# Moving five of the first scan's sixteen state-times-C products from VectorE to GpSimd, with a longer lead for the drives

### Which function is being tuned?

```python
u = jax.nn.silu(xc + conv_b[None, :, None])
x_dbl = jnp.einsum('ke,bel->bkl', x_proj_w, u)
dt_lo, Bm, Cm = x_dbl[:, :DR], x_dbl[:, DR:DR + DS], x_dbl[:, DR + DS:]
delta = jax.nn.softplus(jnp.einsum('er,brl->bel', dt_proj_w, dt_lo) + dt_proj_b[None, :, None])
A = -jnp.exp(A_log)

def step(state, xs):
    d_t, B_t, C_t, u_t = xs
    dA = jnp.exp(d_t[..., None] * A)
    state = state * dA + (d_t * u_t)[..., None] * B_t[:, None, :]
    y_t = jnp.einsum('ben,bn->be', state, C_t)
    return (state, y_t)
...
y = y + D[None, :, None] * u
y = y * jax.nn.silu(z)
return jnp.swapaxes(y, 1, 2)
```

### Which lines change?

In steps 1, 4, 7, 10 and 13 of the first half's scan GpSimd makes the read instead of VectorE, queued behind the drive two steps on. The drives of the first half get a third buffer, which lies in the memory of `acc_sb` (not in use yet), and no longer wait for a read; the drive of step i waits only until states 0 to i-3 are done, so that it may run two steps ahead of the state. B's rows get a fourth buffer in the memory of `x_norm`. Reads now also wait for the read before them, because two engines make them. The loads of B's rows are issued one step earlier.

```diff
@@ -48,6 +48,8 @@
 EARLY_ROUTES = 2
 LOG_CAP = 60.0
 FOLD_RAW = 5
+POOL_READS = (1, 4, 7, 10, 13)
+DRIVE_LEAD = 2
 I32 = mybir.dt.int32
 BLOCKS = HT * TOP1 // P + E1 - 1
 PAIRS = (BLOCKS + 1) // 2
@@ -211,6 +213,13 @@
                 assert PIECE <= EH * HT
             w_split.append(tuple(pair))
 
+        top[0] = region_of["acc_sb"]
+        drive.append(place("drive2", [P, EH, HT]))
+        assert top[0] <= region_of["logits"]
+        top[0] = region_of["x_norm"]
+        b_rows.append(place("b_rows3", [P, HT]))
+        assert top[0] <= region_of["xt_hi0"]
+
         top[0] = shared_region
         ctx_hi = place("ctx_hi", [P, TOKENS], F32R)
         ctx_lo = place("ctx_lo", [P, TOKENS], F32R)
@@ -390,6 +399,13 @@
         routed_units = [u for u in range(len(units)) if routed[u]]
 
 
+
+        def drive_of(i):
+            return drive[i % 3 if i < DS else (i + 1) % 2]
+
+        b_slot = [i % 4 if i < DS else (i - DS) % 3 for i in range(HALVES * DS)]
+        b_landed = [16 * b_slot[:i + 1].count(b_slot[i]) for i in range(HALVES * DS)]
+        b_user = [max((n for n in range(i) if b_slot[n] == b_slot[i]), default=-1) for i in range(HALVES * DS)]
 
         def half_of(k):
             return k % 2
@@ -1398,10 +1414,10 @@
                 i = h * DS + n
                 at.wait_ge("conv", 2 * HALVES)
                 at.wait_ge(f"delta_u{h}", EH)
-                at.wait_ge(f"ld_b{i % 3}", 16 * (i // 3 + 1))
+                at.wait_ge(f"ld_b{b_slot[i]}", b_landed[i])
                 at.wait_ge("state", i - 1)
-                e.tensor_tensor(drive[i % 2][:, :, :], delta_u[:, h, :, :],
-                                b_rows[i % 3][:, :].unsqueeze(1).broadcast_to([P, EH, HT]),
+                e.tensor_tensor(drive_of(i)[:, :, :], delta_u[:, h, :, :],
+                                b_rows[b_slot[i]][:, :].unsqueeze(1).broadcast_to([P, EH, HT]),
                                 ALU.mult).then_inc(sem("drive"), 1)
 
             def scan_state(h, n):
@@ -1411,11 +1427,12 @@
                 at.wait_ge("read", i - 1)
                 factor = decay_bank[n % 2] if h == 0 else decay_t[i % 5]
                 e.tensor_tensor_scan(flat2(state[i % 2][:, :, :]), flat2(factor[:, :, :]),
-                                     flat2(drive[i % 2][:, :, :]), 0.0, ALU.mult, ALU.add).then_inc(sem("state"), 1)
+                                     flat2(drive_of(i)[:, :, :]), 0.0, ALU.mult, ALU.add).then_inc(sem("state"), 1)
 
             def scan_read(h, n):
                 i = h * DS + n
                 at.wait_ge("state", i + 1)
+                at.wait_ge("read", i)
                 at.wait_ge(f"ld_c{i % 3}", 16 * (i // 3 + 1))
                 at.wait_ge("y_sum0", n - 2 if h == 0 else DS + 1)
                 if h == 1:
@@ -1722,7 +1739,8 @@
             find_z_shift(1)
             for n in range(DS):
                 scan_state(0, n)
-                scan_read(0, n)
+                if n not in POOL_READS:
+                    scan_read(0, n)
                 if n == 0:
                     make_delta_u(1)
             scan_state(1, 0)
@@ -2003,12 +2021,21 @@
                 i = h * DS + n
                 at.wait_ge(f"delta_u{h}", EH)
                 at.wait_ge("drive", i)
-                at.wait_ge(f"ld_b{i % 3}", 16 * (i // 3 + 1))
-                at.wait_ge("state", i - 1)
-                at.wait_ge("read", i - 1)
-                e.tensor_tensor(drive[i % 2][:, :, :], delta_u[:, h, :, :],
-                                b_rows[i % 3][:, :].unsqueeze(1).broadcast_to([P, EH, HT]),
+                at.wait_ge(f"ld_b{b_slot[i]}", b_landed[i])
+                at.wait_ge("state", i - DRIVE_LEAD if h == 0 else i - 1)
+                e.tensor_tensor(drive_of(i)[:, :, :], delta_u[:, h, :, :],
+                                b_rows[b_slot[i]][:, :].unsqueeze(1).broadcast_to([P, EH, HT]),
                                 ALU.mult).then_inc(sem("drive"), 1)
+
+            def scan_read(n):
+
+                at.wait_ge("state", n + 1)
+                at.wait_ge("read", n)
+                at.wait_ge(f"ld_c{n % 3}", 16 * (n // 3 + 1))
+                at.wait_ge("y_sum0", n - 2)
+                e.tensor_tensor(read_out[n % 4][:, :, :], state[n % 2][:, :, :],
+                                c_rows[n % 3][:, :].unsqueeze(1).broadcast_to([P, EH, HT]),
+                                ALU.mult).then_inc(sem("read"), 1)
 
             for i in range(5):
                 e.memset(decay_t[i][:, :, :].rearrange("p c (b s) -> p (c b) s", b=HB)[:, :, 0:1],
@@ -2018,6 +2045,8 @@
             scale_norm(1, 2)
             for n in range(1, DS):
                 scan_drive(0, n)
+                if n - DRIVE_LEAD in POOL_READS:
+                    scan_read(n - DRIVE_LEAD)
             scan_drive(1, 0)
             scale_norm(0, 3)
 
@@ -2139,8 +2168,8 @@
                 if n < DS:
                     i = h * DS + n
                     at.wait_ge("bc_stored", 16 * (h + 1))
-                    at.wait_ge("drive", i - 2)
-                    load(b_rows[i % 3][:, :], rows(bc_dram[n:n + 1, h * HT:(h + 1) * HT], P), f"ld_b{i % 3}")
+                    at.wait_ge("drive", b_user[i] + 1)
+                    load(b_rows[b_slot[i]][:, :], rows(bc_dram[n:n + 1, h * HT:(h + 1) * HT], P), f"ld_b{b_slot[i]}")
 
             def load_c(h, n):
                 if n < DS:
@@ -2215,8 +2244,7 @@
             load_b(0, 3)
             store_bc(1)
             for n in range(DS):
-                if n > 0:
-                    load_b(*divmod(n + 3, DS))
+                load_b(*divmod(n + 4, DS))
                 load_c(*divmod(n + 3, DS))
                 if n < SPLIT:
                     fetch(n)
@@ -2227,7 +2255,6 @@
                         load_fold(g)
                     if fold_step.get(2 * g + 1, DS) + 2 == n:
                         store_fold(g)
-            load_b(1, 3)
             load_b(1, 4)
             load_c(1, 3)
             store_fold(KV_HEADS - 2)
```

### What does the profiler show before the change?

How to read it: one execution, slowest core, us unless ns; L and a number is a source line. 1 busy time by engine, 2 the same in 40 slices (tenths; PEclk the granted TensorE clock), 3 DMA queues, 4 the chain that set the end, 5 groups by cost and what they waited for, 6 DMA issues and landing times.

```text
span 691.1 us, 10139 instructions
## 1 busy us (share of the span) xinstructions
PE 635.3 (92%) x3320; PEld 499.8 (72%) x3320; DVE 491.7 (71%) x1039; ACT 388.5 (56%) x795; POOL 275.6 (40%) x280
## 2 busy tenths in 40 slices
PE   6767769999999999999989999999989998899995
PEld 2356544555667888888777899998978987688874
DVE  5999999999965665546556766767657874764455
ACT  4966656464136545445466877777856764422221
POOL 1356610001344343445454655654544771140303
PEclk9669988999999999999999999999999999999998
DMA  6677844665635354454229332332111112255724
GB/s 194 196 273 254 287 158 147 203 205 178 179 114 156 116 167 145 142 167 143 90 75 351 113 119 78 106 124 77 31 31 47 62 57 82 91 162 159 226 95 122
DMA packets 58131, 98.84 MB, mean 143 GB/s; under 512 B 7000, under 2 KB 26976, under 8 KB 58080
## 3 DMA queue, kind: packets, MB, share of 16 engines
q1 hardware_dynamic: 56544, 94.00, 43.0%
q0 software_dynamic: 1536, 4.20, 1.9%
HBM read 78.51 MB, written 19.66 MB: 142 GB/s over the span
## 4 chain that ended last, share of the span: by engine, by line
PE 72%; DVE 17%; ACT 6%; issue 4%; DMA 0%; POOL 0%; DVEq 0%; SPq 0%; ACTq 0%
PE bank L97 15%; PE bank L98 15%; PE bank L99 15%; DVE state L1413 6%; PE bank L579 6%; PE bank L860 5%; PE bank L795 3%; PE bank L590 3%; PE bank L881 3%; PE bank L498 2%; ACT probs L1241 2%; ACT bank L993 1%; PE bank L849 1%; DVE u_sb L1339 1%; DVE stats L1348 1%
## 5 line engine op out<-in xcount | busy, mean ns | idle before, releaser
L1975 POOL TENSOR_TENSOR w_lo<-w_raw,w_hi 128x768 fp32r<-128x768 f32 (+1 forms) x70 | 113.2, 1618 | 184.5 <-ACT w_hi L957 183.7
L97 PE MATMUL bank<-xt_hi,w_hi 128*128 128x512 f32 x224 | 90.3, 403 | 1.3 <-DVE hidden_lo L1330 1.3
L99 PE MATMUL bank<-xt_hi,w_lo 128*128 128x512 f32 x224 | 88.6, 395 | 0.0
L98 PE MATMUL bank<-xt_lo,w_hi 128*128 128x512 f32 x224 | 88.4, 395 | 0.0
L957 ACT ACTIVATE w_hi<-w_raw 128x768 fp32r<-128x768 f32 (+1 forms) x70 | 52.1, 744 | 55.4 <-PE bank L99 44.3
L1241 ACT ACTIVATE probs<-scores,row_min 128x256 f32<-128x256 f32 x128 | 63.8, 501 | 19.7 <-DVE row_min L1804 19.5
L2082 POOL TENSOR_TENSOR probs<-probs,row_scale 128x512 f32<-128x512 f32 x64 | 66.6, 1040 | 5.0
L1804 DVE CUSTOM_DVE_ANT_0 scores<-bank,mask_bias 128x256 f32<-128x256 f32 x128 | 48.8, 418 | 18.3 <-PE bank L99 18.3
L498 PEld LDWEIGHTS bank<-identity,read_out 128*128 128x128 f32 x272 | 36.2, 159 | 30.1 <-DVE read_out L1423 15.5
L957 ACT ACTIVATE probs_t_hi<-bank 128x512 fp32r<-128x512 f32 x64 | 38.2, 597 | 33.2 <-PE bank L795 32.8
L1109 ACT ACTIVATE gated<-bank 128x512 f32<-128x512 f32 x52 | 31.1, 598 | 44.6 <-PE bank L579 29.8
(11 more groups left out here) (227 smaller groups left out, 1640.3 us busy)
## 6 DMA issues: line engine op xcount, KB each, us to landing
w_raw<-in_ffn_w SPq DMA_DIRECT2D x38, 384.0 KB, 3.5
b_rows<-bc_scratch SPq DMA_DIRECT2D x32, 256.0 KB, 4.9
c_rows<-bc_scratch SPq DMA_DIRECT2D x32, 256.0 KB, 4.1
w_raw<-fold_scratch SPq DMA_DIRECT2D x32, 256.0 KB, 2.8
experts<-in_ffn_w SPq DMA_DIRECT2D x16, 384.0 KB, 4.1
route_bc<-route_scratch SPq DMA_DIRECT2D x31, 192.0 KB, 3.4
slots_scratch<-nothing SPq DMA_DIRECT2D x2, 2944.0 KB, 13.2
slots_in<-slots_scratch SPq DMA_DIRECT2D x22, 256.0 KB, 2.9
```

The lines of the kernel that those rows point to most:

```text
L97: e.matmul(out, w_hi, m_hi, start=first, stop=False)
L98: e.matmul(out, w_hi, m_lo, start=False, stop=False)
L99: return e.matmul(out, w_lo, m_hi, start=False, stop=last)
L1975: e.tensor_tensor(lo[:, 0:n], w_raw[(p - WHOLE) % RAW][:, 0:n], hi[:, 0:n].bitcast(F32), ALU.subtract).then_inc(sem("w_lo"), 1)
```

### What were the times without the change?

| | |
|---|---|
| median of 3 runs | 691.73 us (691.63 to 692.74) |
| the profiled execution's own time | 693.16 us |
| its span | 691.1 us |
| VectorE busy from 20 to 90 us | 69.34 of 70 us |
| TensorE, ScalarE, GpSimd busy from 20 to 90 us | 50.25, 51.53, 38.73 us |
| GpSimd drive, 128x1024 fp32 | x16, 2357 ns mean |
| VectorE read, 128x1024 fp32 | x32 (both halves), 1416 ns mean, 1201 to 2826 |
| VectorE state, 128x1024 fp32, first half | x16, 2275 to 2291 ns |
| GpSimd's wait for B's rows, 26 to 90 us | 6.3 us in 3 places, longest 2.4 |
| the first scan | its first state starts at 24.55 us, the first state of the second half at 88.27 us |

### Faster or slower?

Slower: a run takes 0.91% more time than it did.

The changed kernel takes 698.01 us (median of 14 runs, 695.98 to 701.61) against 691.68 us of before (median of 14, 688.39 to 695.81). The ratio is 1.0091, with a 95% interval of 1.0067 to 1.0115: slower by about 6.3 us.

The account below looks back on a forecast made before the run. VectorE, busy almost throughout the first scan, gates the normalisation and TensorE's next stage, so a delay reaches the end nearly whole. Groups +4.5, late rows about -2.5 and start about +1.5 give +3.5 us: 695.2 us, range 687.5 to 703.0.

Parts of the forecast that it names:

- The direction and the main cause: First half's scan: slower (0.68), as VectorE's reads stop while GpSimd multiplies and GpSimd's fourth product per three steps meets a read.
- the state scan does not suffer: First half's scan: a state takes 2.28 us even when overlapped by a GpSimd drive.
- Three steps: First half's scan: three steps take 11.8 us against 10.8, +4.5 us over about four and a half groups.
- The start: Start of the scan: the earlier third drive lengthens delta_u's products by about 1.5 us.
- The late rows: Drives whose B row came late: the longer lead returns their lateness, about 2.5 us.
- The sum: Whole kernel: the terms together give +3.5 us, 695.2 us.
- The first: Scan: products find gaps or run side by side, three steps 9.3 us, about 686 us; faster in all 0.20.
- The second: Scan: back-to-back GpSimd products keep a waiting read out twice, 14 us a group, past 703 us; no separate chance given.

### Why was the prediction right, and which of its terms was wrong?

**The direction and the main cause.** The prediction said that a product of VectorE makes no progress while GpSimd multiplies, and that five more products on GpSimd overfill the time. That is the main cause of the 6.3 us that the changed kernel takes longer (698.0 against 691.7). With B's rows loaded early in both kernels, moving the five reads to GpSimd made three steps of the scan 11.48 us long instead of 10.38, moved the scan's end from 85.18 to 91.09 us, and the time from 0.9929 to 1.0022 of the time before. In the changed kernel itself a read that finds a drive at work takes 3.30 us and ends 1.07 us after the drive; the undisturbed one takes 1.23.

**What they collide on.** With B's rows loaded early and the drives replaced by fills of the same length, which read nothing from SBUF, the read beside them took 1.23 us and three steps 9.4 to 9.6 us; in the same run the read beside the one drive that was still a product took 3.30 us. So it isn't GpSimd's time as such. The state scans of the first half, whose decays lie in PSUM, took 2.26 to 2.29 us in every run. The Trainium skill, "SBUF — State Buffer", section "Who interferes with whom", states just this: a VectorE instruction with two SBUF inputs contends with a GpSimd instruction that reads SBUF, not with one that only writes it, and one with at most one SBUF input, outside the two-port modes, does not contend. The runs agree on all three, with 3.30, 1.23 and 2.28 us.

That it is the decays' place in PSUM that spares the scan is borne out later in the same executions: in the second half's scan the decays lie in SBUF, and there a state that begins beside a product of GpSimd is held back too. One took 3.90 us in the changed kernel with B's rows loaded early, where the others of that half take 2.28:

```profile
176.27 1.81 POOL L1993 TENSOR_TENSOR w_lo<-w_raw,w_hi 128x768 fp32r<-128x768 f32 x1 [3.41 <-ACT w_hi L973]
176.32 3.90 DVE L1429 TENSOR_TENSOR_SCAN state<-decay_t,drive 128x1024 f32<-128x1024 f32 x1
...
183.72 2.28 DVE L1429 TENSOR_TENSOR_SCAN state<-decay_t,drive 128x1024 f32<-128x1024 f32 x1
```

It ends 2.14 us after the product, nearly a whole scan later. So the prediction's reading that the state scan does not suffer holds for the first half only, which is all that its sum needed.

**Three steps.** Predicted 11.8 us, measured 11.48; against 10.84 us before, each group costs 0.64 us and not 1.0. Five groups cost 3.2 us where the prediction had 4.5. The 0.64 is a balance: with B's rows early, moving the read cost 1.10 us a group (11.48 against 10.38), and the longer lead gives 0.46 back (10.38 against 10.84). The pieces were right, each to 0.15 us. From start to start they are 2.5 us of state with GpSimd's read (predicted 2.5), 3.35 for the drive that holds the read back and the read (3.5), then 2.3, 1.15 and 2.2 (2.3, 1.2 and 2.3).

**The start.** Predicted 1.5 us longer, since three drives now run back to back into delta_u's products; from state 0 to state 1 took 9.03 us against 7.17, 1.86 us longer. Right, and a little small. It comes with the lead: with the reads moved alone it was 7.33, and with the drives as fills 5.87.

**The late rows: this step failed.** The drive of each step needs its row of B, and some rows come late. The prediction expected the longer lead and the fourth buffer to give back 2.5 us that late rows of B had cost. They gave nothing back. The lateness cost 2.6 us before (steps of 4.02, 4.78 and 4.60 us where 3.61 is undisturbed) and 2.9 us in the changed kernel (groups of 13.48 and 12.36 us where 11.48 is undisturbed; the profile names the row of B for the first and for a part of the second, and both groups fell back to 11.48 once the rows were early). With the change made but all reads left on VectorE, GpSimd waited 11.6 us for B's rows against 6.3 before. The reason is the queue: B's row stands behind C's row of an earlier step, and that load waits for a read to be done, in the changed kernel one of GpSimd's. A drive that is wanted up to two steps earlier only waits longer for a row that is issued hardly earlier: at 39.69 us for step 6, against 40.71 before. With each B row moved ahead of the C row that held it, the waits vanished, and the scan of the changed kernel ended 2.93 us earlier, at 91.09.

**The sum.** The terms as predicted were +4.5, -2.5 and +1.5, together 3.5 us. As measured at the scan's end, against a state 0 that lay 0.41 us earlier, they are +3.2 for the groups, +0.3 for the rows and +1.9 for the start; state 16 waited 0.49 us more for ScalarE's decay, and about 0.3 us is the rest: 6.2 us, hence a scan's end 5.75 us later. The norm behind it moved by 5.76 us and the median time by 6.3 (4.6 to 8.0 by its interval), so a delay here reaches the end whole, as predicted, within the spread of the runs. The forecast of 695.2 us lay 2.8 below the measured 698.0 and its range held it. The late rows, booked as a gain of 2.5 and measured as a loss of 0.3, account for 2.8 of it. That the other terms together came out right is luck: the groups were 1.3 too dear, the start 0.4 too cheap, and 0.8 us of ScalarE's decay and the rest was not in the sum.

**The rivals that were named.** The first was that GpSimd's products find their gaps, with three steps near 9.3 us and about 686 us in all: only the fills came there. The second, that a waiting read would be kept out twice, at 14 us a group and past 703 us, happened nowhere: with GpSimd's next drive already in its queue, the read that had been waiting always went first.

### What carries over to other kernels?

Before a two-operand product is moved from VectorE to GpSimd, add up, for one period, all of GpSimd's products and VectorE's products with both operands in SBUF: they share one timeline. Here 2.35 us on GpSimd replaced 1.23 us on VectorE, in a period whose only free stretches were three states of 2.28 us already holding three drives. The shared timeline of the changed kernel is full: four products on GpSimd at 2.3 us each and two reads at 1.1 make 11.4 of the 11.48 us. A state scan counts as well once its decays lie in SBUF. And when a producer is let run further ahead, look in the load queue at what stands before its input: a buffer more is worth nothing while its load is issued behind one that waits for the slow side (the same lead, with B's rows first and no read moved, made this kernel 0.7% faster).

### What did the runs show of the hardware that was not expected?

- The exclusion goes both ways and takes turns. A drive let go 0.13 us after a read began took 3.29 to 3.31 us instead of 2.35, that is, it ran behind the read; and between two drives back to back on GpSimd a waiting read ran (5.66 us for the two, 2 x 2.3 plus the read's 1.07). The prediction had thought of only one direction.
- Because of that a drive let go during a read is the better placed one: it ends 2.19 us after the read (42.58 against 40.39), just ahead of the next read, and a step is 3.46 us. The drive that waits for the read's semaphore starts 0.16 us after the read's end, its tail of 0.3 us meets the next read, and the step is 3.61.
- The scan instruction itself is held back when both of its operands lie in SBUF: 3.90 us beside a GpSimd product of 1.81 us, and 2.28 without one.
- The product of 128x1024 fp32 took 2.35 us on GpSimd and 1.23 us on VectorE, a ratio of 1.9. The Trainium skill, "GPSIMD Engine Reference", section "3.1 Elementwise — side-by-side cycle accounting", has 1.96 for twice the length; this trace agrees.
